# First half's cells beside one expert step, its norm, quantiser and first feed-forward tiles beside the next four

### What does this kernel compute?

```python
x = x + tanh(g_xattn[0]) * _L0_xattn_ref(_layernorm(x), ctx_2048, mask, ...)
x = x + tanh(g_ffn[0]) * _L0_ffn_ref(_layernorm(x), ...)        # experts
x = x + tanh(g_xattn[1]) * _L1_xattn_ref(_layernorm(x), ctx_2048, ctx_2048, ...)
x = x + tanh(g_ffn[1]) * _L1_ffn_ref(_layernorm(x), ...)

def _L0_ffn_ref(x, ...):
    output = silu(x @ Ws1) * (x @ Wsg) @ Ws2
    for e in range(7):
        w_e = sum(topk_probas * (topk_idxs == e), axis=-1)
        output = output + silu(x @ W1[e]) * (x @ Wg[e]) @ W2[e] * w_e[..., None]

def _L1_xattn_ref(q, k, v, ...):                                 # cells, 16 heads
    D = exp(log_D - max(log_D, axis=-1))
    C = einsum('bhsd,bhtd->bhst', qh, kh) / sqrt(dh) * D
    normalizer = maximum(abs(C.sum(-1)), exp(-max_log_D))
    h = einsum('bhst,bhtd->bhsd', C / (normalizer + EPS), vh)
    hn = (h - mean(h)) * rsqrt(var(h) + EPS) * ln_scale

def _L1_ffn_ref(x, w_gate, w_up, w_down):
    mx = lambda x, w: einsum('bsh,oh->bso', _q_act(x), _q_w(w))  # blocks of 32 share an exponent
    return mx(silu(mx(x, w_gate)) * mx(x, w_up), w_down)
```

### Which lines change?

The first half's cells are woven into expert step 11 alone. Its norm goes beside step 12 and the first part of 13, its quantiser behind them; the gate and up products of the first three half tiles and the quantiser of tile 0 go between the pieces of steps 13 to 15. Since the experts' weight buffers are still in use there, these tiles take other memory: the quantised half lies in the buffer of the query parts, and the products, SiLU results and turned tiles of tiles 0 and 1 in the buffer of the query stacks, so two of the stack loads get a wait more. The four early half tiles use banks 4 and 5. Steps 12 and 13 use SiLU directly instead of tanh with a VectorE step. Tiles 2 and 3 move ahead too: tile 2's products before the second half's cells, tile 3 into them. Four tiles are left for the pipeline at the end. The `warm` products are placed anew.

```diff
--- before.py
+++ after.py
@@ -93,14 +93,15 @@
 SPLIT_STEPS = range(10, 14)
 
 
-SILU_STEPS = (3, 4, 5, 6, 7, 8, 14, 15)
+SILU_STEPS = (3, 4, 5, 6, 7, 8, 12, 13, 14, 15)
+EARLY = 2
 tanh_steps = lambda w: sum(v // 2 not in SILU_STEPS for v in range(w + 1))
 
 
 PE_WORK = dict(gate=1, up=1, out=1, score=1, values=1, cell_score=1, cell_values=1, gate_up=1, down=1)
 
 
-WARM = ((0, 14), (5, 46), (7, 42), (7, 8), (6, 12), (7, 6))
+WARM = ((0, 14), (0, 26), (6, 56), (7, 8), (6, 12), (7, 6))
 
 
 def weave(main, side, keep=False):
@@ -225,34 +226,40 @@
     plan += st("q_high", 1) + st("gate_rows", 0) + st("gate", 20) + st("q_split", 0, 1) + st("out", 18) + st("gate_scan", 0) + st("up", 20)
     plan += st("accumulate", 18) + st("gate_decay", 0) + st("gate", 21) + st("gate_split", 0) + st("up", 21) + st("mx_turn", 9)
     plan += st("gate_place", 0) + st("out", 19) + st("w_split", 11) + st("accumulate", 19) + st("mx_quantise", 10) + st("mx_grids", 10)
-    plan += weave(expert(11, 11) + expert(12, 12) + expert(13), flat([cells(g) for g in range(4)]) + cells_end(3))
-    plan += weave(expert(14) + expert(15), finish(0))
-    plan += st("out", 30, 31) + st("warm", 0) + st("quantise", 0) + st("accumulate", 30, 31)
-
-
-
-    line = [(1, 0), (2, 1), (3, 2), (4, None), (5, 3), (6, 4), (7, 5), (8, 6), (9, 7)]
+    plan += weave(expert(11, 11), flat([cells(g) for g in range(4)]) + cells_end(3))
+    e13 = expert(13)
+    middle = e13.index(("gate", 27))
+    plan += weave(expert(12, 12) + e13[:middle], finish(0))
+    plan += st("quantise", 0) + e13[middle:]
+
+
+    tile = lambda y: st("gate_up", y) + st("product", y)
+    plan += st("gate", 28) + st("up", 28) + st("out", 26) + st("q_turn", 0) + st("gate", 29) + st("accumulate", 26) + st("up", 29)
+    plan += tile(0) + st("out", 27) + st("accumulate", 27)
+    plan += st("gate", 30) + tile(1) + st("up", 30) + st("out", 28) + st("quantise", 1) + st("gate", 31) + st("accumulate", 28) + st("up", 31)
+    plan += st("out", 29) + st("accumulate", 29) + tile(2) + st("out", 30, 31) + st("accumulate", 30, 31)
+
+
+
+    line = [(6, 4), (7, 5), (8, 6), (9, 7)]
 
     def stage_d(j):
 
         def now(name, back, per_tile=False):
             item = line[j - back] if 0 <= j - back < len(line) else None
-            if item is None or (per_tile and item[1] is None):
-                return []
-            return st(name, item[1] if per_tile else item[0])
-        tile = line[j][1] if j < len(line) and line[j] else None
-        part = lambda hf: [] if tile is None else st("gate_up", 2 * tile + hf) + st("product", 2 * tile + hf)
-        turn_early = j >= 2 and j - 2 < len(line) and line[j - 2] is not None and line[j - 2][1] is None
-        early, late = (now("q_turn", 2), []) if turn_early else ([], now("q_turn", 2))
-        return [now("last", 4, True) + early, part(0), part(1) + late, now("quantise", 0) + now("down", 3, True)]
+            return [] if item is None else st(name, item[per_tile])
+        part = lambda hf: tile(2 * line[j][1] + hf) if j < len(line) else []
+        return [now("last", 4, True), part(0), part(1) + now("q_turn", 2), now("quantise", 0) + now("down", 3, True)]
 
     ready = prepare(1)
-    plan += st("q_turn", 0) + ready[:3] + flat(stage_d(0)[:3]) + ready[3:] + flat(stage_d(0)[3:])
-    plan += flat(stage_d(1)) + st("warm", 1) + flat(stage_d(2)[:3])
-    plan += weave(flat([cells(g, 4) for g in range(4, 8)]), [[]] + stage_d(2)[3:]) + flat(cells_end(7))
-    plan += weave(finish(1), stage_d(3)[:3]) + flat(stage_d(3)[3:])
-    for j in range(4, len(line) + 4):
-        plan += {5: st("warm", 2), 7: st("warm", 3), 9: st("warm", 4), 10: st("warm", 5)}.get(j, []) + flat(stage_d(j))
+    plan += ready[:3] + tile(3) + st("q_turn", 1) + st("gate_up", 4) + st("quantise", 2) + ready[3:6] + st("gate_up", 5)
+    plan += ready[6:7] + st("q_turn", 2) + st("down", 0, 1) + st("warm", 1) + ready[7:] + st("last", 0, 1) + st("product", 4, 5)
+    side = [st("quantise", 3) + tile(6), tile(7), st("q_turn", 3), st("quantise", 4)]
+    plan += weave(flat([cells(g, 4) for g in range(4, 8)]), [[]] + side) + flat(cells_end(7))
+    plan += weave(finish(1), [st("q_turn", 4) + st("down", 2) + st("down", 3), st("last", 2) + st("last", 3)])
+    plan += st("warm", 2) + st("quantise", 5) + st("q_turn", 5)
+    for j in range(len(line) + 4):
+        plan += {2: st("warm", 3), 4: st("warm", 4), 5: st("warm", 5)}.get(j, []) + flat(stage_d(j))
     return plan
 
 
@@ -376,22 +383,29 @@
         hstat = arows[:, :, :].rearrange("p a t -> p (a t)")[:, 0:6 * NH * 64].rearrange("p (q n h) -> p q n h", q=6, n=NH)
 
         wexpf = wexp[:, :, :, :, :].rearrange("p w j c d -> p (w j c d)")
-        xqT = wexpf[:, 0:1024].bitcast(BF16).rearrange("p (c t) -> p c t", c=KC)
-        inter = wexpf[:, 1024:3072].rearrange("p (r t) -> p r t", r=2)
-        sil2 = wexpf[:, 3072:4096].rearrange("p (r t) -> p r t", r=2)
+        partf = parts[:, :, :, :].rearrange("p a q t -> p (a q t)")
+        xqT = partf[:, 2 * HALF:6 * HALF].rearrange("p (c t) -> p c t", c=KC)
+        qf = qrep[:, :, :, :].rearrange("p a h t -> p (a h t)")
+        inter_at = [qf[:, 0:4096].bitcast(F32).rearrange("p (r t) -> p r t", r=2), wexpf[:, 1024:3072].rearrange("p (r t) -> p r t", r=2)]
+        sil2_at = [qf[:, 4096:6144].bitcast(F32).rearrange("p (r t) -> p r t", r=2), wexpf[:, 3072:4096].rearrange("p (r t) -> p r t", r=2)]
         q8 = parts[:, 0, 0:2, :].rearrange("p a t -> p (a t)").bitcast(F8).rearrange("p (r t) -> p r t", r=2)
-        itT = wT[:, 0:2, :, :].rearrange("p w c d -> p (w c d)").bitcast(BF16).rearrange("p (r k t) -> p r k t", r=2, k=8)
+        itT_at = [qf[:, 6144:8192].rearrange("p (r k t) -> p r k t", r=2, k=8),
+                  wT[:, 0:2, :, :].rearrange("p w c d -> p (w c d)").bitcast(BF16).rearrange("p (r k t) -> p r k t", r=2, k=8)]
+        inter = lambda i: inter_at[i >= EARLY][:, i % 2, :]
+        sil2 = lambda y: sil2_at[y >= 2 * EARLY][:, y % 2, :]
+        itT = lambda i: itT_at[i >= EARLY][:, i % 2, :, :]
+        gate_up_bank = lambda y: 4 if y < 2 * EARLY else 2 * (y % 2)
         q_tmp = mxraw[:, :, :].rearrange("p a t -> p (a t)")
         q_out = mx_grid[:, :, :].rearrange("p a t -> p (a t)").bitcast(BF16).rearrange("p (a t) -> p a t", a=2)
 
         NQ = NT + NH
-        q_half = {0: 0, 4: 1}.get
-        q_tile = lambda k: k - 1 if k < 4 else k - 2
+        q_half = {0: 0, 5: 1}.get
+        q_tile = lambda k: k - 1 if k < 5 else k - 2
 
         def q_source(k):
 
             if q_half(k) is None:
-                return inter[:, q_tile(k) % 2, :]
+                return inter(q_tile(k))
             return tok[:, TH * q_half(k):TH * q_half(k) + TH, :].rearrange("p t d -> p (t d)")
 
 
@@ -540,6 +554,10 @@
                 store_parts(sp, 0, u, "cq_stored", u + 1)
                 if u >= 2:
                     sp.wait_ge(s["qk_done"], 8 * (u - 1))
+                if u == 2:
+                    sp.wait_ge(s["q_rounded"], 3)
+                if u == 3:
+                    sp.wait_ge(s["dn_done"], 2)
                 stack_load(sp, qrep, u % 2, 0, u, Q_TERM, s[f"q_stacked{u}"])
 
             def ln_in(k):
@@ -1090,9 +1108,9 @@
                 i, hf = y // 2, y % 2
                 pe.wait_ge(s["xqt_copied"], i // TH + 1)
                 for r, wt, reader in ((0, wgT, "sil_done"), (1, wuT, "inter_ready")):
-                    claim(2 * (y % 2) + r, reader, y + 1)
+                    claim(gate_up_bank(y) + r, reader, y + 1)
                     for k in range(KC):
-                        m = pe.matmul(bank[:, 2 * (y % 2) + r, :], xqT[:, k, P * i:P * i + P], wt[:, k, 512 * hf:512 * hf + 512],
+                        m = pe.matmul(bank[:, gate_up_bank(y) + r, :], xqT[:, k, P * i:P * i + P], wt[:, k, 512 * hf:512 * hf + 512],
                                       start=(k == 0), stop=(k == KC - 1))
                 m.then_inc(s["gu_done"], 1)
 
@@ -1100,7 +1118,7 @@
                 pe.wait_ge(s["it_copied"], i + 1)
                 claim(4 + i % 2, "x_final", i + 1)
                 for k in range(8):
-                    m = pe.matmul(bank[:, 4 + i % 2, 0:D], itT[:, i % 2, k, :], wdT[:, k, :], start=(k == 0), stop=(k == 7))
+                    m = pe.matmul(bank[:, 4 + i % 2, 0:D], itT(i)[:, k, :], wdT[:, k, :], start=(k == 0), stop=(k == 7))
                 m.then_inc(s["dn_done"], 1)
 
             warm_up()
@@ -1274,20 +1292,21 @@
                 act.wait_ge(s["q_turned"], k + 1)
                 n = q_half(k)
                 if n is not None:
+                    act.wait_ge(s["cq_stored"], 16 * 2)
                     act.activation(xqT[:, :, HALF * n:HALF * n + HALF], bank[:, 6, :].bitcast(BF16).rearrange("p (c t) -> p c t", c=2),
                                    ACT.Copy).then_inc(s["xqt_copied"], 1)
                     return
                 i = q_tile(k)
                 if i >= 2:
                     act.wait_ge(s["dn_done"], i - 1)
```

(8 more changed lines are left out.)

### Where does the old version spend its time?

The page is one execution under the profiler, slowest core; times in us unless marked ns, Lnnn a source line. Parts: engine busy times, 40 slices in busy tenths (PEclk is TensorE's granted clock), DMA queues, the critical chain, the costliest instruction groups (busy, mean ns, idle before and its releaser), DMA issues. The chain is left out here.

```text
span 451.8 us, 6890 instructions
## 1 busy us (share of the span) xinstructions
PE 403.7 (89%) x2416; PEld 249.3 (55%) x2416; DVE 337.1 (75%) x841; ACT 156.3 (35%) x235; POOL 137.6 (30%) x160
## 2 busy tenths in 40 slices
PE   7899878899998997999995999999979789877875
PEld 3466545744566553565564667775634266543343
DVE  4478638668865999959899765646895965699895
ACT  3446533513332111241253323322116354340331
POOL 4008950008833433353562542000012130011230
PEclk9899999679999999999999899999999869989797
DMA  8820010003220223222598846244001860000001
GB/s 276 243 78 1 4 31 1 2 0 118 71 93 1 93 94 94 89 97 87 139 231 151 141 117 93 73 63 54 1 0 36 128 95 2 2 1 12 13 23 48
DMA packets 33714, 32.69 MB, mean 72 GB/s; under 512 B 3876, under 2 KB 32784, under 8 KB 33680
## 3 DMA queue, kind: packets, MB, share of 16 engines
q1 hardware_dynamic: 31088, 28.99, 28.2%
q0 software_dynamic: 992, 1.68, 1.2%
q10 hardware_dynamic: 1600, 1.57, 1.1%
HBM read 28.04 MB, written 4.19 MB: 71 GB/s over the span
## 5 line engine op out<-in xcount | busy, mean ns | idle before, releaser
L928 PE MATMUL bank<-xnT,wexp 128*128 128x512 f32 x192 | 89.7, 606 | 0.0
L928 PEld LDWEIGHTS bank<-xnT,wexp 128*128 128x128 f32 x192 | 35.8, 193 | 35.7 <-issue 32.4
L609 POOL TENSOR_TENSOR mx_grid<-parts,bl 128x1024 bf16<-128x1024 fp8e4 x9 | 17.2, 1911 | 125.7 <-DVE parts L1745 125.7
L954 PE MATMUL bank<-wexp,wT 128*128 128x256 f32 x192 | 50.3, 384 | 3.2 <-DVE x L1546 3.0
L1217 ACT ACTIVATE silu_sb<-bank 128x512 f32<-128x512 f32 x32 | 19.1, 597 | 82.5 <-PE bank L928 82.5
L1413 DVE TENSOR_SCALAR probs<-probs,hi 128x512 f32<-128x512 f32 x64 | 35.4, 605 | 11.8 <-ACT probs L1167 11.7
L1167 ACT ACTIVATE probs<-bank 128x1024 f32<-128x1024 f32 x32 | 32.3, 1026 | 31.1 <-PE bank L840 31.0
L954 PEld LDWEIGHTS bank<-wexp,wT 128*128 128x128 f32 x192 | 34.9, 190 | 13.6 <-issue 10.2
L840 PE MATMUL bank<-qrep,krep 32*128 32x256 f32 x256 | 35.6, 409 | 2.1 <-ACT probs L1167 1.1
L594 POOL TENSOR_TENSOR mxraw<-mxraw,mx_grid 128x512 f32<-128x512 f32 x12 | 15.3, 1275 | 66.1 <-DVE mx_grid L1580 66.0
L1662 DVE SCALAR_TENSOR_TENSOR probs<-bank,dexp 128x512 f32<-128x512 f32 x24 | 16.5, 687 | 21.9 <-PE bank L1040 21.9
(11 more groups left out here) (276 smaller groups left out, 799.4 us busy)
## 6 DMA issues: line engine op xcount, KB each, us to landing
wexp<-in_L_ffn_W SPq DMA_DIRECT2D x28, 256.0 KB, 4.1
krep<-part_dram SPq DMA_DIRECT2D x32, 128.0 KB, 5.8
qrep<-part_dram SPq DMA_DIRECT2D x32, 128.0 KB, 4.9
wexp<-in_L_ffn_Wg SPq DMA_DIRECT2D x14, 256.0 KB, 4.4
part_dram<-parts POOLq DMA_DIRECT2D x4, 384.0 KB, 3.0
part_dram<-parts SPq DMA_DIRECT2D x4, 384.0 KB, 4.1
x<-in_x ACTq DMA_DIRECT2D x2, 512.0 KB, 7.5
ctx<-in_ctx SPq DMA_DIRECT2D x2, 512.0 KB, 7.2
```

Source lines behind the costliest of these rows:

```text
L609: gp.tensor_tensor(b3(q_out[:, k % 2, :]), b3(q8[:, k % 2, :]), blocks(bl[:, k % 2, 3, :]), ALU.mult).then_inc(s["q_ready"], 1)
L928: mm = pe.matmul(bank[:, bk, :], lhs, rhs, start=(kk == 0 and q == 0), stop=(kk == KC - 1 and q == len(terms) - 1))
L954: mm = pe.matmul(bank[:, 2 + pair, D * t:D * t + D], hid[k % 2][m][:, col:col + P], wexp[:, k % WR, 2, m, :], start=(m == 0), stop=(m == 1))
```

### How long did it take before?

| what | us |
|---|---|
| median of three runs | 452.88 |
| profiled execution | 453.52 |
| its span | 451.8 |
| TensorE / VectorE / ScalarE / GpSimd busy in the span | 403.7 / 337.1 / 156.3 / 137.6 |
| TensorE, VectorE busy in 290 to 300 us | 10.00, 4.12 |
| TensorE, VectorE busy in 310 to 320 us | 10.00, 7.71 |
| TensorE, VectorE busy in 330 to 340 us | 6.56, 9.02 |
| TensorE, VectorE busy in 350 to 360 us (DMA engines busy 0.96) | 7.10, 9.44 |
| DMA engines load the first of the second half's query stacks | until about 358 |
| TensorE, VectorE busy in 370 to 380 us | 10.00, 6.15 |
| TensorE, VectorE busy in 410 to 420 us (granted clock 0.81) | 6.17, 9.59 |

### What did the forecast say?

TensorE was taken to bound the kernel from 265 to 328 us, then a chain of VectorE's norm and gates, stack loads, second half's cells, norm and last four tiles; +10 - 8.5 + 3 - 2 = +2.5 us, 455.4 us, range 449.0 to 461.5.

### Did it help?

Run time went up by 4.8%.

The changed kernel took 473.35 us, the median of four runs, the kernel before 452.86 us beside it (452.50 to 453.32). The ratio is 1.048, with a 95% interval of 1.040 to 1.056: about 20 us slower, 18.4 by the middle one of the three. The profiled execution took 471.27 us; its span is 469.5 us against 451.8 us.

The account below looks back on a forecast made before the run.

Parts of the forecast that it names:

- the stretch of the first half's cells and the experts: Stretch where TensorE was full from 265 to 328 us; added work lengthens it, so the experts end 10 us later.
- First term, the cells without cover: First half's cells: some seven gaps of about 0.7 us and a bare end, 5 us; 6.5 us with VectorE's bursts.
- Second term, the work put beside steps 12 to 15: Beside the experts: twelve gate and up products, 2.6 us, and the first quantised half's turn, about 0.9 us.
- The gains: Last accumulate to second half's cells: 3.5 us from the quantiser moved, 5 us from the earlier stack load; together 8.5 us.
- The second half's cells: In these cells a tile and a quantiser are added: 3 us.
- The end: From the last half's quantiser on, only a VectorE step or two and some cold clock leave the path: 2 us.
- Tile 3 only filled a wait: Behind the last half's quantiser: tile 3, moved from there, only filled a wait, so its move shortens nothing there.
- The way out that the forecast named: Expert pieces and value products cover nearly all cell gaps; experts end only 4.5 us later, 450 us; chance of faster 0.33.

### Why was the prediction wrong?

It forecast 455.4 us (449.0 to 461.5), 2.5 us slower; the kernel took 473.35 us against 452.86, 20 us slower. The direction was right, the size far outside the range. In the profiled executions (471.27 us for the changed kernel) the spans differ by 17.7 us: 20.2 us more up to the end of the experts and 6.9 us more in the second half's cells, against 9.3 us given back elsewhere (0.1 us is rounding).

- **The step that failed, and the main cause: the stretch of the first half's cells and the experts, forecast 10 us longer, was 20.2 us longer** (100.9 us against 80.7). TensorE was full there before, with 1.0 us idle; after the change it idles 12.2 us, and the granted clock fell behind the longest waits. More than half of it, 10.9 us, is the first half's cells put beside one expert step instead of three. Two terms of the sum were too small, and the clock was no term of this stretch at all.
- *First term, the cells without cover, forecast 6.5 us, measured 10.9 us.* With nothing changed but the cells put beside step 11 alone (and one wait for VectorE's own queue that they need), the kernel took 463.36 us. The waits that the forecast counted, for ScalarE's exponential and VectorE's product on single banks, are there and about as large as said: of 9.0 us idle, 4.5 are they and similar ones. The forecast took them for 5 us, and 6.5 us with VectorE's bursts. What was missed are the other 4.5 us, in a queue that no term of the sum looked at: GpSimd splits step 12's weights (2.34 us) ahead of the keys that TensorE waits for, and itself waits for ScalarE's part of that split. With three expert steps beside the cells the split ran 8 us ahead of the keys; with one it stands right ahead of them. With the split asked for later in that kernel, the 4.1 us wait was gone and the stretch 3.4 us shorter, the kernel 460.31 us; a new wait of 2.3 us for VectorE ate part of the gain. There VectorE needed 2.47 us instead of 0.43 for one step, while the split ran on GpSimd.
- *The low clock was left out.* Behind the 4.1 us wait the same products take 0.43 us apart instead of 0.22, and the granted clock is 0.52 from 269.6 to 275.6 us; before the change the stretch had 0.98 on average, now 0.94. An estimate from these shares: 0.06 x 100.9 = 6 us are missing, against 0.02 x 80.7 = 1.6 us before. The Trainium skill, "TensorE: Matmul & The Clock Gate", under "Wait — 56ns, not 53.3ns?", gives 426.7 ns at 1.2 GHz and 215.7 ns at 2.4 GHz for 512 columns; the trace agrees, with its 0.43 and 0.22 us. The 4.1 us wait so cost about 3 us more behind it (an estimate: 6 us at 0.52).
- *Second term, the work put beside steps 12 to 15, forecast 3.5 us, measured 9.3 us* (100.9 against 91.6). The forecast priced only TensorE's products. In the part behind the cells, 8.3 us longer than with the cells moved alone, taking the three half tiles out gave 2.6 us back, the price of their products; taking the half's quantiser and its turn out as well gave 4.4 us more, though the turn needs 0.5 us of TensorE; the norm, with SiLU for tanh in steps 12 and 13, holds the last 1.3. The remaining 1.0 us of the 9.3 is a lower clock while the cells ran (0.90 against 0.93). VectorE is one queue: the expert's step that frees the bank of the next up product stood behind the 3.9 us of the quantiser (317.54 to 321.40 us), TensorE waited 1.95 us and then ran at a clock of 0.64 for 4.7 us. The norm made it wait 1.55 us in the same way, and of VectorE's 7.6 us of norm ahead of the step that TensorE waited for, 2.1 were one step that took 2.32 us beside GpSimd's split of step 13's weights and 0.20 us before the change. That VectorE had gaps on average before the change (7.7 us busy of 10 beside the norm) said nothing of these bursts. The Trainium skill, "PSUM — Partial Sum Buffer", under "Engine vs sequencer instructions", says that the queues of ScalarE, VectorE and GpSimd are strictly first in, first out; both the split ahead of the keys and the quantiser ahead of the up step are that rule at work in this trace.
- **The gains: forecast 8.5 us up to the start of the second half's cells, measured 5.7 us.** The last accumulate follows the last expert product after 0.9 us instead of 3.3 (2.4 of the forecast 3.5), and the cells start 3.3 us sooner behind it instead of 5. The mechanism was right: the stacks' load now ends the wait (a DMA wait of 1.6 us at the first scores). The gates came 13.1 us behind the last accumulate instead of 10.7: TensorE waited 3.9 us for the norm with nothing to do, and from the norm's end to the gates its turns and products took 8.1 us at a clock of 0.68, against 5.6 us at 1.00 before.
- **The second half's cells: forecast +3 us, measured +6.9 us.** Tile 3's products and SiLU use four of the six banks that hold the cells' exponents and scores, so each holds the other up; only the tile's work was in the sum. With tile 3 and its quantiser put back, these cells took 31.2 us instead of 38.7. The 31.9 us of the kernel before were taken at a clock of 0.93; the same steps took 29.9 us at 1.00 in the run with only the first half's cells moved, so at the same clock the change cost 8.8 us here.
- **The end: forecast -2 us, measured -3.1 us** from the end of those cells on (-1.4 us against the run with only the first half's cells moved, whose steps there are those of the kernel before). "Tile 3 only filled a wait" was wrong: with it put back, the part from the last half's quantiser on took 41.9 us instead of 37.2. So its move, with its quantiser, cost 7.5 us in the cells, 0.7 us between, and gave 4.7 us back, 3.4 us in all in these parts of the traces. The kernels' times do not show it: 470.83 us with tile 3 put back, 470.2 to 475.4 us with it moved.
- The way out that the forecast named (cover for nearly all the gaps, experts 4.5 us later) did not happen: the cells alone made them 10.9 us later.

That VectorE's two long steps were long because of GpSimd's split is read from the traces and not shown by a run that keeps them apart. Open is how much SiLU in place of tanh in steps 12 and 13 gave or cost; it was not tried apart from the norm.

### What carries over to other kernels?

When a stage is woven more densely beside another, list for every engine, also the nearly idle ones, what stands ahead of the instruction that the full engine waits for: here GpSimd was idle for 8.4 us and then 2.3 us late. Spare time of an engine in a slice is no room for a single 4 us burst if the bank of the full engine is freed from the same queue. And price a new wait of TensorE with the slow stretch that may follow it (4.7 us at a clock of 0.64 and 6 us at 0.52 here), not only with its length. Before a GpSimd step is moved, look at what VectorE does beside it in its new place.

### What did the runs show of the hardware?

Some VectorE steps grew to the length of the GpSimd step beside them: a TENSOR_SCALAR on 128x512 took 2.47 us beside a weight split of 2.45 us and 0.43 us without one, and one on 128x64 took 2.32 us beside a split of 2.39 us and 0.20 us without.

One wait of 4.08 us was followed by 6 us at a granted clock of 0.52, and one of 1.95 us by 4.7 us at 0.64, while one of 1.55 us (at 310.63 us, for VectorE) left the clock at 1.00. The changed kernel's executions spread over 5 us (470.2 to 475.4), at mean clocks of 0.935 to 0.945, the slowest with the lowest clock. The steps ahead of the first cell, the same in every kernel here, took 247.8 to 254.3 us in the eight profiled executions, at mean clocks of 0.97 to 0.94, so a difference of a few us between two kernels' times says little without the stretch that it comes from.
